# TensorE's work dealt anew over the 32 units of a state scan

### What does this kernel compute?

```python
# first layer, last block: 8 low-rank experts mixed by a softmax
out = einsum('bsk,bskd->bsd', alpha, uvx)
# second layer, first block: a state scan (EMBED 256, STATE 16)
x_proj = x @ proj_in_w.T + proj_in_b
delta  = softplus(x_proj @ B_w.T)
def step(h, inp):                       # over 256 time steps
    h = h * sigmoid(A) + x_t[:, :, None] * d_t[:, None, :]
    y_t = h.sum(axis=1) @ C_w.T + D_param * x_t
y = y @ proj_out_w.T + proj_out_b       # then y + x, layer norm
# second layer, second block: latent cross attention, 16 heads
kv_c = ctx @ W_kvc;   k_rope = rope(kv_c @ W_kr)
q_c  = x @ W_dq;      q_rope = rope(q_c @ W_qr)
scores = (q_nope . k_nope + q_rope . k_rope) * scale   # masked, softmax
```

### Which lines change?

The first key latents (w_kvc, w_kr and the key tables) are loaded earlier, in a group of their own, behind the last low-rank product. TensorE makes key latents in units 5 and 7, in banks 4 and 7; the key ropes all go through bank 7, in units 13, 15, 16 and 18, each behind the copy of the one before. State sums 0 to 6 are at units 6, 9, 14, 17, 21, 25 and 30; the output projections of tiles 0 to 3 at 19 and 20, two tiles to a bank; query pairs 0 to 3 at 26 to 29. VectorE's pieces move to other scans, and ScalarE and GpSimd get one written order in place of the loop over units; GpSimd's two later key_low and pair additions follow it.

```diff
@@ loads
             load("half_bias", half_bias, d["half_bias"].partition_broadcast(P))
+            sp.wait_ge(sem("f_v"), 8)
+            load("w_kvc", w_kvc)
+            load("w_kr", w_kr)
+            load("tab_kc", tab_kc)
+            load("tab_ks", tab_ks)
             sp.wait_ge(sem("fin"), 3 * NT)
@@ TensorE
             def key_ropes(half, r):
-                if r:
+                if half or r:
+                    pe.wait_ge(sem("kr_out"), 2 * half + r)
+                else:
                     pe.wait_ge(sem("k_tokT"), 1)
-                else:
-                    pe.wait_ge(sem("k_latT"), 4)
-                if half and r:
-                    pe.wait_ge(sem("s_zT"), 1)
-                mm(key_rope_bank(half, r)[:, :], w_kr[:, r, :], keys_b[0:KVC, half * HALF:(half + 1) * HALF],
+                mm(bank[7][:, :], w_kr[:, r, :], keys_b[0:KVC, half * HALF:(half + 1) * HALF],
                    start=True, stop=True).then_inc(sem("k_rope"), 1)
...
             for n in range(SCAN_UNITS):
                 decays(n)
-                if n % 4 == 1 and n > 4:
-                    if n == 5:
-                        pe.wait_ge(sem("const_p"), 5)
-                        pe.wait_ge(sem("fold_out"), 6)
-                    if n == 21:
-                        pe.wait_ge(sem("kr_out"), 3)
-                    state_sums(n // 4 - 1)
...
                 if 3 <= n < 7:
                     mixed_out(n + 1)
+                if n == 5:
+                    loaded(pe, "w_kvc", "w_kr")
+                    pe.wait_ge(sem("f_bc_s"), 8)
+                    key_latents(0)
+                if n == 6:
+                    pe.wait_ge(sem("fold_out"), 6)
+                    state_sums(0)
+                if n == 7:
+                    pe.wait_ge(sem("ln_r"), 3 * NT)
+                    key_latents(1)
                 if n == 9:
+                    pe.wait_ge(sem("k_latT"), 2)
                     ln_transposes(2, 1)
+                    latents_by_token()
+                    state_sums(1)
                 if n in (10, 11):
                     in_proj(1, (n - 10,))
                 if n == 12:
                     step_sizes(1)
+                if n == 13:
+                    key_ropes(0, 0)
                 if n == 14:
+                    state_sums(2)
+                if n == 15:
                     steps_by_state(1)
                     inverses_by_state(1)
-                if n == 15:
-                    loaded(pe, "w_kvc", "w_kr", "w_dq")
-                    pe.wait_ge(sem("s_spread"), 4 + 3)
-                    key_latents(0)
+                    key_ropes(0, 1)
                 if n == 16:
-                    key_latents(1)
+                    key_ropes(1, 0)
                 if n == 17:
-                    latents_by_token()
-                    key_ropes(0, 0)
+                    state_sums(3)
                 if n == 18:
-                    key_ropes(0, 1)
-                if n == 19:
-                    pe.wait_ge(sem("kr_out"), 2)
                     outputs(0)
-                if n == 20:
-                    key_ropes(1, 0)
+                    key_ropes(1, 1)
+                if n in (19, 20):
+                    final(3, (2 * n - 38, 2 * n - 37), out3)
                 if n == 21:
-                    key_ropes(1, 1)
-                    final(3, (0, 1), out3)
-                if n == 22:
-                    final(3, (2, 3), out3)
+                    pe.wait_ge(sem("kr_out"), 4)
+                    state_sums(4)
+                if n == 23:
+                    ln_transposes(3, 0)
+                if n == 24:
+                    loaded(pe, "w_dq")
+                    query_latents(0)
                 if n == 25:
-                    ln_transposes(3, 0)
-                if n == 27:
-                    query_latents(0)
-                if n == 29:
+                    state_sums(5)
+                if n == 26:
                     pe.wait_ge(sem("q_split"), 3)
                     pe.wait_ge(sem("operand_lo"), QC_AT + 1)
-                if n >= 29:
-                    query_pair(n - 29)
-            query_pair(3)
+                if 26 <= n < 30:
+                    query_pair(n - 26)
+                if n == 30:
+                    state_sums(6)
@@ VectorE
-                if m in (7, 9, 11, 13):
-                    residual(2, m // 2 + 1, 1.0, mixed_bank)
-                if m == 22:
+                if m in (7, 8, 9, 11):
+                    residual(2, {7: 4, 8: 5, 9: 6, 11: 7}[m], 1.0, mixed_bank)
+                if m == 26:
                     positive_part(1)
-                if m == 24:
+                if m == 28:
                     step_done(1)
-                if m == 27:
+                if m == 29:
                     ratios(1)
-                if m == 29:
+                if m == 30:
                     parts_of_ratios(1)
+                if m == 33:
+                    weigh_sums(0)
...
-                if m == 57:
+                if m == 48:
                     query_low(0)
                     loaded(dve, "tab_qc", "tab_qs")
-                if m in (60, 62):
-                    rotate_pair((m - 60) // 2)
+                if m in (50, 52, 54, 56):
+                    rotate_pair((m - 50) // 2)
...
-            rotate_pair(2)
-            rotate_pair(3)
@@ ScalarE, the new order (it was a loop over units)
+            latents_out(0)
+            act.wait_ge(sem("ln_rstd"), 6)
+            act.wait_ge(sem("ln_shift3"), 1)
+            shifted(range(4, NT), "ln_x")
+            latents_out(1)
+            ln_out(2, 1)
...
+            projected(1)
+            softplus(1)
+            steps_spread(1)
+            inverses_spread(1)
+            ropes_out(0, 0)
+            steps_out(1)
+            high_of_ratios(1)
+            ropes_out(0, 1)
+            af(small[:, 0, 0:1], small[:, 1, 0:1], ACT.Exp)
+            ropes_out(1, 0)
...
+            squared_distance(0)
+            ropes_out(1, 1)
...
+            shifted(range(4), "ln_x3")
+            squared_distance(1)
+            ln_out(3, 0)
+            query_high(0)
+            for n in range(FIRST):
+                latent_pair(n)
```

More of the change, by code:

```diff
@@ L271, in build @@
             "ld_out": ("wo", "ctxT"), "ld_fold": ("w_uqT", "w_ukT", "w_uvT", "w_o"),
-            "ld_ffn": ("w1", "vT", "uw", "w2s", "vecs", "wBT", "seg", "wgateT", "sel_e"),
+            "ld_ffn": ("w1", "vT", "uw", "w2s", "vecs", "wBT", "seg", "wgateT", "sel_e",
+                       "sel_k"),
             "ld_scan": ("pinT", "poutT", "Cw2", "half_bias"),
-            "ld_latent": ("wqr_raw", "wqr_swp", "w_dq", "w_kvc", "w_kr", "tab_kc", "tab_ks", "iota4"),
-            "ld_sel": ("sel_k",),
+            "ld_latent": ("wqr_raw", "wqr_swp", "w_dq", "iota4"),
+            "ld_keys": ("w_kvc", "w_kr", "tab_kc", "tab_ks"),
             "ld_tabs": ("tab_qc", "tab_qs"),
@@ L378, in out3_bank @@
         def out3_bank(i):
-            return bank[(4 if i < 4 else 6) + i % 2][:, 0:D]
+            if i < 4:
+                return bank[4 + i // 2][:, i % 2 * D:(i % 2 + 1) * D]
+            return bank[6 + i % 2][:, 0:D]
         def expert_sum(e):
@@ L408, in mixed_bank, with key_bank, step_bank @@
             return bank[i if i < 4 else (5, 7)[i % 2]][:, 0:D]
-        def key_rope_bank(half, r):
-            return bank[((5, 4), (7, 6))[half][r]]
+        def key_bank(half):
+            return bank[(4, 7)[half]]
+        def step_bank(half):
+            return bank[(2, 4)[half]]
         def expert_tile(place):
@@ L467, in _ @@
             load("w_dq", w_dq)
[L468 to L471, removed]
             load("iota4", iota4)
@@ L538, in final @@
                 for i in tiles:
-                    if i >= 2:
+                    if i >= (4 if k == 3 else 2):
                         pe.wait_ge(sem("ln_r"), 8 * k + i - 1)
@@ L984, in step_sizes @@
                 pe.wait_ge(sem("s_xpT"), 2 * (half + 1))
-                o = bank[(2, 7)[half]]
+                o = step_bank(half)
                 for i in range(4):
@@ L1049, in key_latents @@
                 for c in range(DC):
-                    last = mm(bank[4 + half][:, :], w_kvc[:, c, :],
+                    last = mm(key_bank(half)[:, :], w_kvc[:, c, :],
                               ctxT[:, 2 * half:2 * half + 2, c, :], start=(c == 0), stop=(c == DC - 1))
@@ L1057, in latents_by_token @@
                 for i in range(NT):
-                    last = pe.transpose(bank[4][:, KVC * i:KVC * i + KVC], keys_b[0:KVC, i * P:(i + 1) * P],
+                    last = pe.transpose(bank[7][:, KVC * i:KVC * i + KVC], keys_b[0:KVC, i * P:(i + 1) * P],
                                         ident[0:KVC, 0:KVC])
@@ L1363, in residual @@
             def residual(k, i, scale, place):
-                dve.wait_ge(sem("fin"), NT * k + (i // 2 * 2 + 2 if k == 4 else i + 1))
+                dve.wait_ge(sem("fin"), NT * k + (i // 2 * 2 + 2 if k == 4 or k == 3 and i < 4 else i + 1))
```

(158 more changed lines are left out.)

### Where does the old version spend its time?

One profiled execution on the slowest core, in us unless ns is written; L12 is line 12 of the kernel. 1 busy time (PEld: TensorE's weight loads), 2 busy tenths in 40 slices (PEclk: granted clock), 3 DMA queues, 4 the chain that ended last, 5 costly groups with the idle time before them and its releaser, 6 DMA issues.

```text
span 684.9 us, 12334 instructions
## 1 busy us (share of the span) xinstructions
PE 644.3 (94%) x4380; PEld 490.7 (72%) x4380; DVE 476.0 (70%) x1063; ACT 336.5 (49%) x766; POOL 316.5 (46%) x424
## 2 busy tenths in 40 slices
PE   8989989999998889788999999999999999999995
PEld 5856677868765334256888878886679888888884
DVE  6577668867649688878776868875375666666556
ACT  4756536364361332326888987875542222222224
POOL 5326624401214603344786757776334444444421
PEclk9999999999999899879999999999999999999998
DMA  8000007000100100000111121000102111111001
GB/s 264 4 3 2 2 2 289 22 1 1 47 0 30 49 1 15 1 0 7 27 28 29 28 96 26 24 24 1 70 25 70 46 47 47 47 47 46 1 1 62
DMA packets 15948, 26.28 MB, mean 38 GB/s; under 512 B 3792, under 2 KB 10672, under 8 KB 15504
## 3 DMA queue, kind: packets, MB, share of 16 engines
q1 hardware_dynamic: 15600, 25.24, 11.5%
q10 hardware_dynamic: 288, 0.26, 0.1%
HBM read 20.90 MB, written 1.05 MB: 32 GB/s over the span
## 4 chain that ended last, share of the span: by engine, by line
PE 74%; DVE 16%; ACT 3%; issue 3%; POOL 2%; DMA 1%; SPq 1%; POOLq 0%; DVEq 0%; ACTq 0%
PE psum L514 40%; DVE A L1710 5%; PE psum L1223 5%; PE psum L1234 4%; PE psum L575 4%; PE psum L1029 2%; PE psum L630 2%; PE psum L672 2%; DVE stats L1376 2%; PE psum L532 1%; DVE x_tok L1373 1%; DVE A L1508 1%; PE psum L1020 1%; PE psum L636 1%; DVE A_rounded L1585 1%
## 5 line engine op out<-in xcount | busy, mean ns | idle before, releaser
L514 PE MATMUL psum<-parts 128*128 128x512 f32 (+2 forms) x1407 | 248.8, 331 | 4.7 <-ACT A L2239 3.0
L514 PEld LDWEIGHTS psum<-parts 128*128 128x128 f32 (+1 forms) x1407 | 214.4, 192 | 36.5 <-issue 5.7
L2368 ACT ACTIVATE A<-psum 128x512 f32<-128x512 f32 x44 | 26.3, 598 | 115.5 <-PE psum L514 115.5
L1854 DVE TENSOR_TENSOR A<-A,psum 128x512 f32<-128x512 f32 x44 | 30.1, 687 | 70.6 <-ACT A L2368 58.4
L1978 ACT ACTIVATE probs<-probs,neg_max 128x256 f32<-128x256 f32 x128 | 63.8, 500 | 28.8 <-DVE neg_max L1447 28.6
L1710 DVE TENSOR_TENSOR_SCAN A<-psum,A 128x512 f32<-128x512 f32 x64 | 73.5, 1201 | 5.8 <-PE psum L1020 5.8
L1447 DVE CUSTOM_DVE_ANT_0 probs<-psum,ctxT 128x256 f32<-128x256 f32 x128 | 48.8, 418 | 33.8 <-PE psum L514 31.7
L2455 POOL TENSOR_SCALAR probs<-probs,row_rec 128x256 f32<-128x256 f32 x128 | 62.2, 503 | 17.4 <-DVE row_rec L1456 14.3
L514 PE MATMUL psum<-parts,A_rounded 128*128 128x256 f32 x372 | 56.0, 284 | 0.0
L514 PEld LDWEIGHTS psum<-parts,A_rounded 128*128 128x128 f32 x372 | 49.1, 190 | 1.8 <-issue 1.5
L1892 DVE TENSOR_TENSOR parts<-A,parts 128x512 fp32r<-128x512 f32 x44 | 48.9, 1111 | 0.1
(11 more groups left out here) (296 smaller groups left out, 1215.6 us busy)
## 6 DMA issues: line engine op xcount, KB each, us to landing
A<-in_experts SPq DMA_DIRECT2D x12, 384.0 KB, 3.1
C<-in_experts SPq DMA_DIRECT2D x10, 384.0 KB, 3.0
C<-parts_plain SPq DMA_DIRECT2D x108, 32.0 KB, 1.8
A<-in_w_o SPq DMA_DIRECT2D x1, 2048.0 KB, 12.5
x_tok<-in_x_tok SPq DMA_DIRECT2D x1, 1024.0 KB, 6.5
ctxT<-in_ctxT SPq DMA_DIRECT2D x1, 1024.0 KB, 9.0
A<-in_w_uqT SPq DMA_DIRECT2D x1, 768.0 KB, 6.7
out<-x_tok SPq DMA_DIRECT2D x6, 128.0 KB, 1.8
```

The source lines that it names most:

```text
L514: ins = mm(o, left[l], right[r], start=first and n == 0, stop=last and n == 2, skip_group_check=True)
L1854: tt(hid1[:, k % AHEAD, :], silu1[:, place % 2, :], bank[2 + place % 2][:, :], ALU.mult).then_inc(sem("m_mul"), 1)
```

### What were the times without the change?

| | us |
|---|---|
| median of 3 runs | 687.36 |
| lowest and highest | 686.93, 687.46 |
| the profiled execution's own time | 686.64 |
| its span | 684.9 |
| PE busy in the span | 644.3 (94%) |
| DVE busy | 476.0 (70%) |
| ACT busy | 336.5 (49%) |
| POOL busy | 316.5 (46%) |

### Did it help?

Slower: a run takes 0.93% more time than it did.

The changed kernel took 693.52 us in the median (691.37 to 697.00, 4 runs) against 687.41 (686.93 to 688.28): a ratio of 1.0093, 95% interval 1.0058 to 1.0127. It is slower. Run again, ten times on another occasion, it took 690.70 (688.53 to 697.83) against 687.85: 1.0041, interval 1.0003 to 1.0079. Slower both times, by 3 to 6 us. Two of the first four executions took 691.4 and 691.5 us and two 695.5 and 697.0, so that median lies between two groups; of the ten, seven are in the shorter group.

A forecast was written before the change was run, and what follows sets the result against it. The prediction took VectorE to set the pace inside the scan units. Its terms, 3.9 + 4.35 - 1.6 - 1.5, gave 5.2 us saved and 682.2 us, between 678.5 and 687.0, with faster at 0.80.

The forecast's parts named there:

- VectorE's wait of 3.9 us for the second half's step sizes goes: At positive_part, VectorE's first step on the second half's step sizes: reading the projection two units later removes 3.92 us.
- I had expected this wait to stay at 2.00: VectorE's 2.00 us before a scan stays: transposes await a layer norm, and state sum 1 stands before the next decays.
- 4.35 us come back because the last state sum can follow the last scan: At the end of the scans: with all query pairs inside, state sum 7 follows the last scan, gaining 4.35 us.
- Two more rotations, 1.6 us, come in between scans: Two rotations from behind the last scan, each two 0.4 us instructions, now stand between scans and cost 1.6 us.
- 1.5 us of new VectorE waits: At query_low and the rotations, reads one or two scans behind their products cost VectorE an estimated 1.5 us.
- Inside the scan units VectorE sets the pace and TensorE only has to keep ahead: In the 32 scan units: 64 scans of 1.2 us set the pace; TensorE keeps decay products at most four scans ahead.
- An earlier start reaches the end whole: Behind the last scan TensorE is busy 15.00 of 15 us with unchanged work, so the whole gain reaches the end.
- The way in which I had said it could end slower: VectorE held 3 us at three or four places: 10.5 us of waits against 6.7 gained, near 691 us; slower 0.12.
- the one I named: Key ropes share one bank, each waiting for the copy before it; this or query_low might hold VectorE 3 us repeatedly.

### Why was the prediction wrong?

I forecast 682.2 us, faster by 5.2; it was slower by 3 to 6. The main cause: VectorE now reads each query result too early in its order, behind products that ran mostly at TensorE's lower clock (granted 0.57 in the mean of that stretch). The first two reads waited 2.79 and 3.12 us, for the query latents (3.73 us of TensorE) and for a pair behind a state sum (3.64). For the later ones, TensorE could start a query pair only once a certain scan was done, and the rotation that reads the pair stood one scan further on; this closed a ring of scan, decay product, query pair and rotation of 4.35 us a turn where VectorE's own work is 2.9, and cost waits of 0.49, 1.35 and 1.35. With these reads moved two scans down and nothing else changed the kernel took 684.5 us instead of 690.7, and with the query group put back where it was it took 685.6.

Of the 10.1 us between the forecast and the two traces (5.2 faster, 4.9 slower in the span), 5.8 are the new waits that I put too low and 3.7 a gain that did not come.

Point by point:

- VectorE's wait of 3.9 us for the second half's step sizes goes, and that is a gain. The wait did go, but the gain did not come: VectorE's waits up to scan 48 were 9.0 us after and 9.1 before: 3.56 at a scan whose decay product stood behind state sum 1 (I had expected this wait to stay at 2.00), 1.89 at the step ratios, 2.69 at the sum weighing that waits for state sum 3. Scan 48 began at 279.52 us, against 279.75. A removed wait was taken for a gain without asking which wait ends last next. State sums 1 and 3 took 3.64 and 3.57 us at the lower clock, and I had put nothing down for that.
- 4.35 us come back because the last state sum can follow the last scan. It did: that scan ended at 311.60, and the sum began at 311.65. But the size was mostly one of the clock: with the query group put back where it was, in a trace whose pairs took 1.30 to 1.33 us and not 2.12 to 2.29, the last state sum began only 1.1 us behind the last scan. There the move would have had 1.1 us to gain. That the size came out is luck.
- Two more rotations, 1.6 us, come in between scans. They did, at 0.65 to 0.68 us each from start to next start, so 1.3 us.
- 1.5 us of new VectorE waits, because the reads stand one or two scans behind their products. This is the step that turned the sign. The waits from scan 48 on were 9.6 us (2.79, 3.12, 0.49, 1.35, 1.35, 0.52), 7.3 more than the 2.28 before. I had seen the distance, but the estimate of 1.5 had no time of a product behind it, and none at the lower clock, though the trace of the kernel before already had a state sum of 3.64 us and pairs of 2.29 there. In the changed kernel a pair took 2.29 us, the query latents 3.73, state sum 5 3.64. With TensorE held at the full clock by 14 added matmuls the same waits were 2.9 us and the kernel took 687.7.
- Inside the scan units VectorE sets the pace and TensorE only has to keep ahead. Not in this stretch: from scan 48 to the last state sum the chain of waits runs through TensorE for 65% of the time before the change and 75% after it.
- An earlier start reaches the end whole. Right, in the other direction: from state sum 7 to the end both traces have 378 us, so every microsecond of delay was paid.
- The way in which I had said it could end slower, waits of 10.5 us at query_low and in a ring and a time near 691, is close to what came (9.6 us of waits; 690.7 to 693.5), and I gave it 0.12. The size is partly luck, as the ring was not the one I named: no wait of VectorE ended on a key rope; it was the pairs and their rotations. Only the part on query_low was right.

From scan 48 to state sum 7 the traces have 26.9 us before and 32.1 after. The terms give it: +7.3 of waits, +2.2 of other time of VectorE (1.3 of it the two rotations), -4.3 behind the last scan is 5.2.

What stays open: the size of the slowdown in a single execution. When the changed kernel was run again, three of ten executions took 695.8 us or more, the others 691.0 or less. A trace of each kind shows the difference in the first part, where the clock was 0.54 against 0.86 between 244 and 268 us and scan 48, where the last 16 scans begin, came at 287.4 against 279.5. Of the traces of five edited kernels with the same first part, four also have scan 48 at 285 us or later and one at 280.5. No run shows what keeps the clock up there. Nor is it settled how much of the 6.2 us is the first read's and how much the rotations': with the rotations alone moved the kernel took 686.6 us.

### What carries over to other kernels?

When work of one engine is moved into another engine's loop, place the reader by the time its producer takes at the slower clock and with what stands ahead of it in the producer's order, not by the step after it; two scans of distance made 6.2 us here. Look in the chain of waits for a pattern that repeats: a turn longer than the busy time of any one engine in it is a ring, and moving the one read that closes it can be enough. And a stage where TensorE and another engine keep pace with each other should be priced at both clock levels, also where a gain is read from it: the 4.35 us behind the last scan were 1.1 in a trace with the query pairs at the full clock.

### What did the runs show of the hardware?

The granted clock in these stretches has two levels, and TensorE's instructions follow it: a state sum took 1.92 or 3.64 us, a query pair 1.33 or 2.29, where no change of the clock fell into it. In the first trace of the changed kernel TensorE waited 2.32 and 0.62 us for scans at 272 to 275 us, and from 275 to 285 the clock was 0.50; with six matmuls added at that place, and eight further on, it was 1.00 from 276 to 310. Waits as long as 2.32 us are not needed for the fall: in the kernel with all reads two scans later the clock was 0.99 from 274 to 278 us, where TensorE waited 0.62, 0.62, 0.45 and 0.33 us, and 0.52 from 278 to 285. The Trainium skill, page "TensorE: Matmul & The Clock Gate", section "What's actually happening", says that the throttled state, at half rate, is the default and activity releases it. The run with the added matmuls agrees: the clock of 276 to 310 us was 0.57 without them and 1.00 with them.

Two things more. Near full occupation does not show the higher clock: from 244 to 268 us TensorE was busy 23.45 of 24 us at 0.54, for the same work counts as more busy time at the lower clock (a state sum 3.64 us and not 1.92). And the same program spent that stretch at 0.54 in one execution and 0.86 in another, and scan 48 came 7.8 us later in the first.
